# Destination ids by a broadcast DMA of 16-bit rows instead of TensorE's spread, and scores by one product a unit, in a two-layer graph network

## The chip, the cores and the metric

One Trainium2 chip, one core. The metric is the device time of one execution in microseconds (us). The engines are TensorE (PE; its weight loads are listed as PEld), VectorE (DVE), ScalarE (ACT), GpSimd (POOL) and SyncE (SP, which here issues DMAs).

## The reference, cut to what matters

There are N = 12,500 nodes with 128 features, and 212,500 directed edges sorted by destination, with 128 attributes each. Layer 0 is an attention layer of 4 heads of 32:

```
h = x @ W.T
att = leaky_relu(a_src . h[src] + a_dst . h[dst])       # per head
out = segment_sum(att * h[src], dst)                     # then x1 = x + ...
```

Layer 1 takes, for every edge, a product of the concatenation of h[src], h[dst] and the edge's attributes with two weight matrices (one goes through a gate), and sums the gated messages by node. Normalizations by node stand ahead of the layers. The kernel computes both layers in one launch.

## The kernel before, in words

Edges come in G = 208 groups of 1024 (J = 8 units of 128 edges). Edges are sorted by destination, so the destinations of a group lie in a window of 128 nodes that starts at `win[g]`. A group's edge-by-node matching is turned into matrix products by one-hot matrices: `to_edge` (node on the partition, 1024 edges along the row) and `to_node` (edge on the partition, node along the row).

The program has these stages: preparation and node products, the **by-dst loop of layer 0**, node products again, the **by-dst loop of layer 1**, a by-src loop, and the final sums. The two by-dst loops take one group a step, 208 steps each, unrolled by 4 (TensorE) or 8 (VectorE, GpSimd). Each engine runs its own program in a fixed order; semaphores join them. No planner moves anything.

How `to_edge` is made, in both loops: VectorE subtracts the window's start from the group's ids (`rel_b`, bf16, line L1226; `rel`, f32, L1228). TensorE spreads `rel_b` to all partitions by eight products with an identity (`spread_rel`, L673), and VectorE compares the 1024 spread values in PSUM with the partition's number (`by_node`, L1232).

One step of the by-dst loop of layer 0, for group q:

- TensorE (`by_dst_step`, L744): the keys of group q-1 turned over (`turn_keys`, L718 and L719, 16 products), the messages of q-1 summed (`sum_messages`, L730, 16 records), the places of q-2 found (`find_places`, L710 and L711, 16), the destination's scores brought to the edges (L757: 8 units by 3 bf16 parts of the scores, 24 products that accumulate; the semaphore `expanded` at their end), the ids of q+1 spread (L673, 8), and the keys of q-1 matched (`match_keys`, L737 and L740, 10).
- VectorE (`by_dst_step`, L1366): the messages of q-1 (`messages`: the sum of scores `lin` L1351, the slope L1354, the product L1356), the next gather's indices (`next_gather`, L1244), `by_node`, `relative`, the digits of the run lengths (`split_run`, L1337 to L1345, behind a wait for `match_keys` of q-1), the one-hot key (L1252), `to_node` (L1236), then **a wait for `expanded` and for the places**, the place picked (`pick`, L1328, L1331), and the window's sums added (L1364).
- GpSimd: eight indirect gathers of 128 rows each (L558), released by `next_gather`.
- SyncE: one load a group of the window's scores `sdw` (L358), released by `expanded`.

One step of the by-dst loop of layer 1: TensorE turns the edge attributes over (`turn_edges`, L793, 8 records), spreads the next ids (L673, 8), and makes the edge products (`edge_products`, L806 and L808, 32 records); VectorE's step begins with `by_node`, which waits for the spread and for the products that still read the buffer (`z1_up`); ScalarE evicts (L982, L988); GpSimd writes the rows by eight indirect scatters (L576); SyncE loads the window's rows and the edge attributes (L389, L371, L376), released by `z1_up`.

Of the kernel before, what the change touches and what calls it, by code (L numbers as in the profile page):

```python
# [32 lines left out]
I32 = mybir.dt.int32  # L33


def gnn_kernel(nc, x, src, dst, edge_attr, W, a, W_weight, b_weight, W_gate, b_gate, out):
# [24 lines left out]
    with ExitStack() as ctx:  # L61
# [18 lines left out]
        table_b = dram("table_b", [N + P, 2 * F])  # L80
        parts = dram("parts", [(G + 1) * GE, YW])
# [82 lines left out]
        rel_b = sb("rel_b", [P, J], BF16)  # L164
# [11 lines left out]
        spread = ps[:, 0:2, :]  # L176
# [3 lines left out]
        tp = ps[:, 6, :]  # L180
        SCORES = F + J * B
# [20 lines left out]
        def prep_int(k):  # L202
            return rows[:, k].rearrange("p j f -> p (j f)")[:, 0:2 * GE].bitcast(I32).rearrange(
                "p (s e) -> p s e", s=2)

# [33 lines left out]
        rel_up, rel_b_up = sems("rel_up", 2), sems("rel_b_up", 2)  # L239
        spread_up, to_edge_up = sems("spread_up", 2), sems("to_edge_up", 2)  # L240
# [24 lines left out]
        both_in, out_st, both_added = sems("both_in", 6), sems("out_st", 6), sem("both_added")  # L265
        late_added = sem("late_added")
# [28 lines left out]
        def slot_rounds(s, layer):  # L295
            return layer * (T // XU + (1 if s == 0 else 0))

# [3 lines left out]
        def _(sp):  # L301
# [43 lines left out]
            nodes(0)  # L345
            passes = sp.value_load(passes_i[0:1, 0, 2:3], min_val=1, max_val=WINDOWS)
# [33 lines left out]

            for s in range(U):
                load_edges(s, s, GE)
# [8 lines left out]
            def load_part(turn, g, s, n):  # L391
                load_window(turn, g, s)
                load_edges(g, s, n)

            with sp.Fori(0, passes) as w:
# [10 lines left out]
                for s in range(U):  # L406
                    sp.wait_ge(z1_up, 4 * (U * (w * GU + GU) + s + 1))
                    sp.sem_inc(past_waits, 1)
                    load_edges(s, s, GE)
# [3 lines left out]
            for s in range(U):  # L413
                sp.wait_ge(ea_in[s], 32 * (passes * GU + 1))
            sp.sem_inc(past_waits, 1)
# [20 lines left out]
            for k in range(LAST):  # L436
                if k >= 6:
                    sp.wait_ge(out_st[k % 6], 16 * (k // 6))
# [7 lines left out]
            for k in range(6):  # L446
                sp.wait_ge(out_st[k], 16 * len(range(k, LAST, 6)))

        @block.gpsimd
        def _(pool):  # L450
# [95 lines left out]
            for s in range(U):  # L546
                pool.wait_ge(placed[s], 32)
            pool.wait_ge(windows_known, 1)
# [63 lines left out]
        def _(pe):  # L612
# [914 lines left out]
```

## Time and profile before

| what | value |
|---|---|
| time, median of 3 runs (lowest to highest) | 7195.37 us (7190.42 to 7203.55) |
| the profiled execution: its time, its span | 7196.54 us, 7194.9 us |
| mean granted TensorE clock | 0.764 of full speed |
| busy: PE, PEld, DVE, ACT, POOL | 70%, 55%, 45%, 26%, 51% |
| the gathers and scatters of the by-dst loops (L558, L576) | 1664 + 1664 instructions, 801.4 + 797.5 + 1636.7 us busy |

The by-dst loop of layer 0 lies at about 307 to 3392 us, that of layer 1 at about 3520 to 6145 us. A share of busy time is a mean over stages with different limits, so the rows below are cut to stages. The ends of matrix products in the trace are modelled; when a product is done is read from the engine that waits for its semaphore. A releaser is inferred; "remote" stands where none was found in the trace, and since there is one core here it is then the code that tells what was waited for.

### The profile page before, as it was taken

How to read it: one execution, taken by the hardware profiler on the slowest of the kernel's cores; microseconds unless marked ns; L12 is line 12 of the kernel's file. 1: busy time of each engine (PE TensorE's matmuls, PEld its weight loads, DVE VectorE, ACT ScalarE, POOL GpSimd, SP SyncE). 2: the span in 40 equal slices, each digit the busy share in tenths (PEclk: the TensorE clock that was granted, in tenths of full speed). 3: DMA queues.
4: the chain of work that ended last, by engine and by line, in shares of the span. 5: the costliest groups of instructions: out<-in, count | busy, mean ns of one | idle time of the engine just before them, and what ended most of it. 6: DMA issues, size and time to landing. Idle time of an engine off the chain costs nothing.

```text
span 7194.9 us, 127052 instructions
## 1 busy us (share of the span) xinstructions
PE 5016.3 (70%) x37279; PEld 3925.2 (55%) x37279; DVE 3253.2 (45%) x7151; ACT 1841.6 (26%) x3919; POOL 3657.4 (51%) x3902
## 2 busy tenths in 40 slices
PE   4566666666666666665987777777877788788884
PEld 3244444444444544444566666666666666566663
DVE  5555555555454555556521112111211121788885
ACT  3011111111111111112522222222222222555552
POOL 4255555555455555552366666666666666333332
PEclk7666666666666666667988888888888888999997
DMA  4122222222222222222644444444444444899897
GB/s 145 26 50 49 48 49 48 49 48 50 48 49 49 49 48 49 49 49 53 223 137 135 134 138 136 134 134 137 136 134 137 136 134 136 276 270 271 262 270 261
DMA packets 449554, 852.54 MB, mean 118 GB/s; under 512 B 122015, under 2 KB 269013, under 8 KB 449359
## 3 DMA queue, kind: packets, MB, share of 16 engines
q1 hardware_dynamic: 208447, 431.71, 19.9%
q0 software_dynamic: 177280, 379.88, 19.0%
q10 hardware_dynamic: 63792, 40.55, 1.8%
q8 instruction: 13, 0.21, 0.0%
q14 instruction: 22, 0.18, 0.0%
HBM read 551.67 MB, written 306.49 MB: 119 GB/s over the span
## 4 chain that ended last, share of the span: by engine, by line
PE 32%; another core or an unknown queue 21%; DVE 18%; issue 15%; DMA 10%; DVEq 1%; POOLq 1%; SPq 0%; ACT 0%; POOL 0%; ACTq 0%
PE ps L808 12%; PE ps L806 12%; DMA late<-xn 6%; DVE msg L1356 4%; DVE to_node L1236 3%; PE ps L793 3%; DVE hot L1252 3%; DMA x<-xn 2%; PE ps L655 1%; PE ps L673 1%; DVE picked L1328 1%; PE ps L730 1%; DVE run_parts L1340 1%; PE ps L686 1%
## 5 line engine op out<-in xcount | busy, mean ns | idle before, releaser
L576 POOL DMA_INDIRECT parts<-rows,sidx x1664 | 1636.7, 984 | 988.9 <-ACT rows L988 515.1
L1232 DVE TENSOR_SCALAR to_edge<-ps,iota_p 128x1024 bf16<-128x1024 f32 (+1 forms) x417 | 535.4, 1284 | 2084.4 <-remote 1474.8
L806 PE MATMUL ps<-w_edge,gat 128*128 128x256 f32 x3328 | 1136.5, 418 | 243.8 <-issue 235.3
L808 PE MATMUL ps<-nodes_w,to_edge 128*128 128x256 f32 x3328 | 1133.3, 416 | 248.0 <-issue 241.9
L558 POOL DMA_INDIRECT gat<-table,sidx x832 | 801.4, 963 | 868.5 <-DVE sidx L1244 543.0
L558 POOL DMA_INDIRECT rows<-table,sidx x832 | 797.5, 959 | 730.3 <-DVE sidx L1244 486.6
L730 PE MATMUL ps<-msg,to_node 128*128 128x128 f32 x3328 | 761.8, 422 | 428.6 <-DVE msg L1356 421.9
L730 PEld LDWEIGHTS ps<-msg,to_node 128*128 128x128 f32 x3328 | 710.2, 324 | 467.9 <-issue 467.9
L808 PEld LDWEIGHTS ps<-nodes_w,to_edge 128*128 128x128 f32 x3328 | 689.9, 208 | 438.0 <-issue 345.3
L806 PEld LDWEIGHTS ps<-w_edge,gat 128*128 128x128 f32 x3328 | 670.2, 207 | 413.5 <-issue 332.0
L971 ACT ACTIVATE earlier<-ps,less_three 128x512 bf16<-128x512 f32 x416 | 263.2, 683 | 2380.3 <-remote 2308.2
L988 ACT ACTIVATE rows<-ps 128x512 f32<-128x512 f32 x832 | 465.4, 605 | 1382.6 <-PE ps L808 841.7
L1328 DVE TENSOR_TENSOR picked<-ps,hot 128x256 f32<-128x256 f32 x208 | 88.3, 425 | 1376.4 <-remote 1374.1
L719 PE MATMUL ps<-hot 128*128 128x256 bf16 (+7 forms) x1664 | 405.0, 301 | 193.2 <-issue 190.8
L718 PE MATMUL ps<-ident_b,hot 128*128 128x128 bf16 x1664 | 395.4, 285 | 189.2 <-issue 183.6
L1463 DVE TENSOR_TENSOR gat<-ps,rows 128x1024 f32<-128x1024 f32 x416 | 491.9, 1226 | 40.9 <-PE ps L844 40.3
L844 PE MATMUL ps<-nodes_w,to_edge 64*128 64x256 f32 x3328 | 444.0, 409 | 2.6 <-ACT to_edge L1012 2.6
L740 PE MATMUL ps<-hot_t 128*128 128x128 bf16 x1664 | 235.5, 242 | 256.1 <-issue 252.9
L982 ACT ACTIVATE gat<-ps 128x512 f32<-128x512 f32 x416 | 236.1, 610 | 559.4 <-remote 492.4
L719 PEld LDWEIGHTS ps<-hot 128*128 128x128 bf16 x1664 | 209.3, 127 | 294.8 <-issue 285.9
L844 PEld LDWEIGHTS ps<-nodes_w,to_edge 64*128 64x128 f32 x3328 | 326.4, 199 | 73.3 <-issue 36.4
L718 PEld LDWEIGHTS ps<-ident_b,hot 128*128 128x128 bf16 x1664 | 208.7, 127 | 278.6 <-issue 278.4
(214 smaller groups left out, 7079.2 us busy)
## 6 DMA issues: line engine op xcount, KB each, us to landing
rows<-parts SPq DMA_DIRECT2D x208, 1028.0 KB, 6.7
ea<-in_edge_attr SPq DMA_DIRECT2D x422, 256.0 KB
nodes_w<-table_b SPq DMA_DIRECT2D x208, 128.0 KB
parts<-rows,sidx POOLq DMA_INDIRECT x1664
nodes_w<-table_a SPq DMA_DIRECT2D x416, 64.0 KB, 4.5
gat<-table,sidx POOLq DMA_INDIRECT x832
rows<-table,sidx POOLq DMA_INDIRECT x832
x1w<-x ACTq DMA_DIRECT2D x208, 64.0 KB
```

The lines of the kernel that those rows point to most:

```text
L558: nc.gpsimd.indirect_dma_start(out=fetched(s)[:, j * TW:(j + 1) * TW], out_offset=None, in_=table0, in_offset=bass.IndirectOffsetOnAxis(ap ...
L576: nc.gpsimd.indirect_dma_start(out=parts, out_offset=bass.IndirectOffsetOnAxis(ap=sidx[:, s, j:j + 1], axis=0), in_=rows[:, s, j, :], in_o ...
L718: pe.transpose(turned_b[:, j, :], twice, ident_b[:]).then_inc(turned_ps, 1)
L719: mmi = pe.matmul(ps[:, 7, j * B:J * B], twice, hot_j[:, s, j, 2, :].unsqueeze(1).to_broadcast([P, J - j, B]), start=(j == 0), stop=(j == ...
L730: mmi = pe.matmul(out_ps, to_node[:, s % 2, j * P:(j + 1) * P], msg[:, s % 2, j * F:(j + 1) * F], start=(j == 0), stop=(j == J - 1))
L806: pe.matmul(z, eat[:, s % 2, j // 4, (j % 4) * P:(j % 4 + 1) * P], w_edge[:], start=True, stop=False)
L808: mmi = pe.matmul(z, to_edge[:, s % 2, j * P:(j + 1) * P], nodes_w[:, s, :], start=False, stop=True)
L844: mmi = pe.matmul(ps[:, 4 + u // 2 * 2 + a, (u % 2) * 2 * F:(u % 2 + 1) * 2 * F], to_edge[a * H:(a + 1) * H, s % 2, u * P:(u + 1) * P], no ...
L988: nc.scalar.activation(rows[:, s, 2 * k:2 * k + 2, 0:2 * F], ps[:, 4 + k, :].rearrange("p (j f) -> p j f", j=2), ACT.Copy).then_inc(part_u ...
L1232: return nc.vector.tensor_scalar(to, spread.rearrange("p b n -> p (b n)"), iota_p[:], None, ALU.is_equal)
L1356: nc.vector.tensor_tensor(msg[:, s % 2, :].rearrange("p (j h d) -> p j h d", j=J, h=HEADS), row[:, :, 0:F].rearrange("p j (h d) -> p j h d ...
L1463: nc.vector.tensor_tensor(pre[:, s % 2, 4 * h:4 * h + 4, :].rearrange("p (a j) f -> p a j f", a=2), ps[:, 4 + 2 * h:6 + 2 * h, :].rearrang ...
```

## The change

The ids of each group are written in preparation, as 16-bit integers, to a DRAM tensor `dst_rows` (one row of 1024 a group; one copy on VectorE and one store on ScalarE's queue for each of two halves). In both loops SyncE reads one row a group to all 128 partitions (a DMA with a broadcast source, 256 KB written): in layer 0 to two slots in the unused half of `to_edge`, in layer 1 to four slots in buffers that only layer 0 used. `by_node` compares that row with `numbers`, a column a group that holds window start plus partition number, computed once a pass. `spread_rel` and `rel_b` go. The scores take 8 products of 128x12 (all three parts side by side), and VectorE adds the three parts (one `tensor_reduce` ahead of `lin`). The last four steps of layer 1 are peeled. SyncE's layer 0 loop waits for `to_edge` of two groups earlier, so that the window's scores are loaded two steps ahead, not four.

```diff
-            def spread_rel(phase, f):
-                pe.wait_ge(rel_b_up[phase], f)
-                for j in range(J):
-                    mmi = pe.matmul(spread[:, j // 4, (j % 4) * P:(j % 4 + 1) * P],
-                                    rel_b[:, j:j + 1].to_broadcast([P, P]), ident_b[:], start=True, stop=True)
-                mmi.then_inc(spread_up[phase], 1)
...
-                pe.wait_ge(to_edge_up[0], q + 1)
+                pe.wait_ge(to_edge_up[0], q + 3)
                 pe.wait_ge(sdw_in[s], 16 * (turn + 1))
                 for j in range(J):
-                    for k in range(3):
-                        mmi = pe.matmul(ps[:, 4, SCORES + j * HEADS:SCORES + (j + 1) * HEADS], to_edge_b[:, j * P:(j + 1) * P],
-                                        sdw[:, s, k * HEADS:(k + 1) * HEADS], start=(k == 0), stop=(k == 2))
+                    mmi = pe.matmul(ps[:, 4, SCORES + j * 3 * HEADS:SCORES + (j + 1) * 3 * HEADS],
+                                    to_edge_b[:, j * P:(j + 1) * P], sdw[:, s, :], start=True, stop=True)
                 mmi.then_inc(expanded, 1)
-                spread_rel(0, q + w + 2)
...
-            def edge_products(s, q, f, turn):
-                pe.wait_ge(to_edge_up[1], f + 1)
-                spread_rel(1, f + 2)
+            def edge_products(s, q, turn):
+                pe.wait_ge(to_edge_up[1], q + 1)
...
+            def load_ids(at, g, done):
+                sp.dma_start(at, dst_rows[bass.ds(g, 1), :].to_broadcast([P, GE])).then_inc(done, 16)
...
                     for s in range(U):
+                        sp.wait_ge(to_edge_up[0], U * (w * GU + i) + s + 1)
+                        sp.sem_inc(past_waits, 1)
                         sp.wait_ge(expanded, U * (w * GU + i) + s + 1)
                         sp.sem_inc(past_waits, 1)
+                        load_ids(ids0(s % 2), U * i + s, ids0_in[s % 2])
                         first = window_start(U * i + s)
                         sp.dma_start(sdw[:, s, :], score_dst[bass.ds(first, P), :]).then_inc(sdw_in[s], 16)
...
                 load_window(turn, g, s)
+                load_ids(ids1(s), g, ids1_in[s])
                 load_edges(g, s, n)
...
-                nc.vector.tensor_scalar(rel_b[:], ids, win[:, bass.ds(g, 1)], None, ALU.subtract).then_inc(
-                    rel_b_up[phase], 1)
...
-                return nc.vector.tensor_scalar(to, spread.rearrange("p b n -> p (b n)"), iota_p[:],
-                                               None, ALU.is_equal)
+                return nc.vector.tensor_scalar(to, ids, numbers[:, bass.ds(g, 1)], None, ALU.is_equal)
...
-                nc.vector.tensor_tensor(lin[:], ps[:, 4, SCORES:SCORES + J * HEADS].rearrange(
-                    "p (j h) -> p j h", j=J), row[:, :, F:TW], ALU.add).then_inc(dve0, 1)
-                dve.wait_ge(dve0, 2 * q + 1)
+                nc.vector.tensor_reduce(lin[:], ps[:, 4, SCORES:SCORES + J * 3 * HEADS].rearrange(
+                    "p (j k h) -> p j h k", j=J, k=3), AX.X, ALU.add).then_inc(dve0, 1)
+                dve.wait_ge(dve0, 3 * q + 1)
+                nc.vector.tensor_tensor(lin[:], lin[:], row[:, :, F:TW], ALU.add).then_inc(dve0, 1)
```

TensorE's order in the by-dst loop of layer 0, from the last product of the places on. Before:

```order
L711 MATMUL ps<-ones_b,earlier 128x32
L757 MATMUL ps<-sdw,to_edge 128x4 x24
L671 ISA
L673 MATMUL ps<-ident_b,rel_b 128x128 x8
L735 ISA
L737 MATMUL ps<-before_b,ident_b 128x512
L740 MATMUL ps<-hot_t 128x128 x4
```

And now, with the changed kernel's line numbers (L736 is the places' last product, L762 and L765 match the keys):

```order
L736 MATMUL ps<-ones_b,earlier 128x32
L778 REGISTER_ALU
L781 MATMUL ps<-sdw,to_edge 128x12 x8
L760 ISA
L762 MATMUL ps<-before_b,ident_b 128x512
L765 MATMUL ps<-hot_t 128x128 x4
```

Sixteen of the 24 score products and the eight spread products are gone; the keys' match follows the scores directly. A full step went from 90 records to 66, by the counts given above (each f32 product is two records).

VectorE's order in the same loop, from the message chain to `relative`. Before:

```order
L1364 TENSOR_TENSOR x1o<-ps,x1w 128x128
L1351 TENSOR_TENSOR lin<-ps,gat 128x32
L1353 ISA
L1354 SCALAR_TENSOR_TENSOR ps<-lin 128x32
L1355 REGISTER_ALU
L1356 TENSOR_TENSOR msg<-gat,ps 128x1024
L1244 COPY sidx<-src_i 128x8
L1375 ISA
L1232 TENSOR_SCALAR to_edge<-ps,iota_p 128x1024
L1226 TENSOR_SCALAR rel_b<-dstf,win 128x8
L1228 TENSOR_SCALAR rel<-dstf,win 128x8
```

And now (`span` is the buffer that `numbers` names):

```order
L1392 TENSOR_TENSOR x1o<-ps,x1w 128x128
L1377 TENSOR_REDUCE lin<-ps 128x32
L1379 ISA
L1380 TENSOR_TENSOR lin<-lin,gat 128x32
L1381 REGISTER_ALU
L1382 SCALAR_TENSOR_TENSOR ps<-lin 128x32
L1383 REGISTER_ALU
L1384 TENSOR_TENSOR msg<-gat,ps 128x1024
L1270 COPY sidx<-src_i 128x8
L1403 ISA
L1259 TENSOR_SCALAR to_edge<-to_edge,span 128x1024
L1255 TENSOR_SCALAR rel<-dstf,win 128x8
```

One reduction comes into the chain ahead of the messages, `rel_b` leaves, and `by_node` reads its ids from SBUF (the upper half of `to_edge`) and not from PSUM.

## Rows read from the trace of the kernel before

**Rows 1.** View by windows, core 0; busy us, granted clock (PEclk), DMA share.
```profile
core 0: us, PE busy (x) PEld busy (x) DVE busy (x) ACT busy (x) POOL busy (x), PEclk, DMA share, GB/s
307.00:3336.00 3029.00, 1864.42 (x18040) 1486.44 (x18041) 1549.07 (x3209) 470.24 (x801) 1537.67 (x1600) 0.63 0.21 49
3336.00:3392.00 56.00, 41.30 (x630) 38.47 (x630) 53.15 (x112) 16.62 (x29) 0.00 (x0) 0.91 0.06 17
3520.00:6145.00 2625.00, 2075.06 (x9985) 1667.92 (x9982) 507.02 (x1876) 677.16 (x1253) 1636.53 (x1664) 0.85 0.45 135
```

**Rows 2.** Waits of 307 to 3336 us: who waited for what, us in total, times, longest.
```profile
DVE picked L1328 <- remote: 1374.1, 198, 7.4
```

**Rows 3.** Timeline, VectorE, one step under gathers: start, us, instruction, [idle before it].
```profile
2017.42 0.42 DVE L1328 TENSOR_TENSOR picked<-ps,hot 128x256 f32<-128x256 f32 x1 [7.16 <-remote]
2018.00 0.42 DVE L1331 TENSOR_REDUCE pos<-picked 128x256 f32 x1 [0.15 <-DVE picked L1328]
...
2018.98 1.22 DVE L1356 TENSOR_TENSOR msg<-gat,ps 128x1024 f32<-128x1024 f32 x1
...
2020.49 1.28 DVE L1232 TENSOR_SCALAR to_edge<-ps,iota_p 128x1024 bf16<-128x1024 f32 x1
...
2021.82 0.46 DVE L1228 TENSOR_SCALAR rel<-dstf,win 128x8 f32 x1
...
2032.72 0.42 DVE L1328 TENSOR_TENSOR picked<-ps,hot 128x256 f32<-128x256 f32 x1 [7.15 <-remote]
```

**Rows 4.** Timeline, GpSimd, the eight gathers of one step: the first and the last.
```profile
2006.03 0.95 POOL L558 DMA_INDIRECT gat<-table,sidx  x1 [5.61 <-DVE sidx L1244]
...
2014.93 0.95 POOL L558 DMA_INDIRECT gat<-table,sidx  x1 [0.30 <-issue]
```

**Rows 5.** Timeline, TensorE, the same step, from its score products to the pick.
```profile
2008.84 0.74 PE L757 MATMUL ps<-sdw,to_edge 128*128 128x4 bf16 x24
...
2017.42 0.28 PE L719 MATMUL ps<-hot 128*128 128x96 bf16 x1
```

**Rows 6.** Timeline, one step behind the last gather: VectorE's messages and `rel`, TensorE's spread.
```profile
3342.72 1.22 DVE L1356 TENSOR_TENSOR msg<-gat,ps 128x1024 f32<-128x1024 f32 x1
...
3345.56 0.22 DVE L1228 TENSOR_SCALAR rel<-dstf,win 128x8 f32 x1
...
3346.93 0.46 PEld L673 LDWEIGHTS ps<-ident_b,rel_b 128*128 128x128 bf16 x8
...
3350.77 1.22 DVE L1356 TENSOR_TENSOR msg<-gat,ps 128x1024 f32<-128x1024 f32 x1
```

**Rows 7.** Timeline, a step at the turn of a loop: second and last gather, and VectorE.
```profile
1254.87 0.95 POOL L558 DMA_INDIRECT rows<-table,sidx  x1 [1.13 <-issue]
...
1262.00 0.42 DVE L1328 TENSOR_TENSOR picked<-ps,hot 128x256 f32<-128x256 f32 x1 [4.97 <-remote]
1262.40 0.95 POOL L558 DMA_INDIRECT rows<-table,sidx  x1 [0.30 <-issue]
```

**Rows 8.** Timeline, the loop's start, VectorE and the last of 16 gathers in a row.
```profile
313.05 1.22 DVE L1356 TENSOR_TENSOR msg<-gat,ps 128x1024 f32<-128x1024 f32 x1
...
335.42 0.94 POOL L558 DMA_INDIRECT gat<-table,sidx  x1 [0.30 <-issue]
339.45 0.42 DVE L1337 TENSOR_TENSOR run<-ps,run 128x256 int32<-128x256 f32 x1 [14.33 <-remote]
...
344.42 1.22 DVE L1356 TENSOR_TENSOR msg<-gat,ps 128x1024 f32<-128x1024 f32 x1
```

**Rows 9.** Waits of 3520 to 6145 us (the by-dst loop of layer 1).
```profile
DVE to_edge L1232 <- remote: 1474.8, 117, 21.1
...
DVE to_edge L1232 <- PE ps L673: 252.9, 73, 9.0
```

**Rows 10.** Timeline, SyncE's DMA issues for one group under scatters, first and last.
```profile
4614.91 0.00 SPq L389 DMA_DIRECT2D nodes_w<-table_b  x1
...
4620.01 0.00 SPq L376 DMA_DIRECT2D ea<-in_edge_attr  x1
```

More of the change, by code:

```diff
@@ L180, in gnn_kernel @@
         tp = ps[:, 6, :]
+        numbers = span
         SCORES = F + J * B
@@ L446, in _ @@
             for k in range(6):
-                sp.wait_ge(out_st[k], 16 * len(range(k, LAST, 6)))
+                sp.wait_ge(out_st[k], 16 * len(range(k, LAST, 6)) + loaded(k))
         @block.gpsimd
@@ L893, in _ @@
             act.wait_ge(consts, N_CONST)
+            for k in range(len(CH)):
+                act.wait_ge(short_up, k + 1)
+                act.dma_start(dst_rows[k * P:(k + 1) * P, :], short_ids(k)).then_inc(ids_stored, 16)
             def root(n, s):
@@ L1413, in _, with numbers_step @@
                 pick(U - 1, q - 1, G - 1)
-                dve.wait_ge(spread_up[0], (w + 1) * (G + 1))
             nodes(1)
             link(nc.vector.tensor_copy(start[:], base[:]))
+            def numbers_step(s, q, g, turn, last):
+                at = rel[:, s, :]
+                dve.wait_ge(rel_up[1], q + 1)
+                nc.vector.tensor_scalar(above[:], at, 0.0, None, ALU.is_ge).then_inc(dve1, 1)
+                dve.wait_ge(to_edge_up[1], q + 1)
+                nc.vector.tensor_tensor(shift[:], pos[:, bass.ds(g, 1), :].rearrange("p g j -> p (g j)"),
+                                        dump_k[:], ALU.subtract).then_inc(dve1, 1)
+                if not last:
+                    relative(1, dst_of(g + 1), g + 1, s + 1)
+                dve.wait_ge(dve1, 4 * q + 1)
+                nc.vector.scalar_tensor_tensor(inside[:], at, float(P), above[:], ALU.is_lt, ALU.mult).then_inc(dve1, 1)
+                dve.wait_ge(dve1, 4 * q + 3)
+                nc.vector.tensor_tensor(shift[:], shift[:], inside[:], ALU.mult).then_inc(dve1, 1)
+                dve.wait_ge(placed[s], 16 * J * turn + 32)
+                nc.vector.tensor_copy(rows[:, s, :, 2 * F:2 * F + 1].rearrange("p j o -> p (j o)"),
+                                      srcf[:, bass.ds(g, 1), :].rearrange("p g j -> p (g j)"))
+                dve.wait_ge(dve1, 4 * q + 4)
+                nc.vector.tensor_tensor(sidx[:, s, :], shift[:], dump[:], ALU.add).then_inc(sidx_up, 1)
+                if not last:
+                    dve.wait_ge(ids1_in[(s + 1) % U], 16 * ((turn + 1 if s == U - 1 else turn) + 1))
+                    dve.wait_ge(z1_up, 4 * U + 4 * q)
+                    by_node(to_edge[:, (s + 1) % 2, :], ids1((s + 1) % U), g + 1).then_inc(to_edge_up[1], 1)
             with dve.Fori(0, passes) as w:
@@ L1421, in _ @@
                 relative(1, dst_of(0), 0, 0)
-                dve.wait_ge(spread_up[1], w * G + w + 1)
-                by_node(to_edge[:, 0, :]).then_inc(to_edge_up[1], 1)
+                dve.wait_ge(ids1_in[0], 16 * (w * GU + 1))
+                by_node(to_edge[:, 0, :], ids1(0), 0).then_inc(to_edge_up[1], 1)
                 dve.wait_ge(nodes_done, 2)
-                with dve.Fori(0, GU) as i:
+                with dve.Fori(0, GU - 1) as i:
                     turn = dve.snap(w * GU + i)
@@ L1444, in _ @@
[L1444 to L1450 removed]
+                        numbers_step(s, U * turn + s, U * i + s, turn, False)
@@ L1452, in compare @@
+                turn = dve.snap(w * GU + GU - 1)
+                for s in range(U):
+                    numbers_step(s, U * turn + s, G - U + s, turn, s == U - 1)
             def compare(s, q, turn):
```

82 lines of the change are left out of this document (40 added, 42 removed).

## The prediction

> **What bounds the kernel now.** I read the windows first, to have one limit at a time. Layer 0's by-dst loop takes 3029 us for 1600 gathers, that is 200 steps of eight, 15.15 us a step; VectorE is busy for 1549 of it and GpSimd for 1538, so neither fills it [rows 1]. Then I asked what waits longest: VectorE, ahead of its pick, for something that the trace names "remote", 1374.1 us in 198 waits, 6.9 a step [rows 2]. In the code this wait is for `expanded` (the scores) and for the places. The timeline of one step shows it: the pick starts at 2017.42 and the next at 2032.72, 15.30 later, after 7.15 of idle time [rows 3].
>
> TensorE's records do not explain this wait. The 24 score products are recorded at 2008.84 and take 0.74 us, yet the pick is released only at 2017.42 [rows 5]. What lies between are the gathers, from 2006.03 to 2015.88 (9.85 us) [rows 4]. The stretch behind the last gather is the control: the same step with no gather beside it has its message products 8.05 us apart, with no idle time that counts (VectorE 53.15 of 56 us) [rows 1, 6]. So while GpSimd issues indirect DMAs, TensorE's work is acknowledged late. The granted clock is 0.63 in the one stretch and 0.91 in the other [rows 1], far too little for a factor of ten.
>
> How fast does TensorE get on under gathers? From the score products' record to the pick, 8.58 us went by: if the 24 of them took all of it, one costs 0.36 us [rows 5]. By the records in the same stretch, 24 score, 8 spread, 10 match and 12 turning products started in these 8.58 us, 0.16 each: the rows are the first and the last of these 54, and the order of the step gives those between [rows 5].
>
> **The change part by part, layer 0.** A step goes from 90 records to 66.
>
> Scores: 8 products in place of 24, at 0.16 to 0.36 us: 1.3 to 2.9 us in place of 8.58. VectorE's wait of 7.15 would fall by 5.7 or more. Reduction: one more instruction in the chain that follows, so on the path; it costs between nothing and the 0.42 us of the nearest reduction, over 256 elements [rows 3]. I take 0.24 for 96 elements, over half of it, as not all of an instruction's time shrinks with its elements. Chain alone: 15.15 - 5.7 + 0.24 = 9.7 us. But then GpSimd is the limit: eight gathers at (2014.93 - 2006.03) / 7 = 1.27 us are 10.2 us [rows 4]. And TensorE's remaining products must be done somewhere too, so I make its budget. At 0.36 us, the 9.85 us of gathers let 27 records pass; the other 63 of 90 pass in the 5.3 us without gathers, 0.084 each; the step behind the last gather agrees (90 in 8.05, at most 0.089 each) [rows 4, 6]. For 66 records: 27 under the gathers, 39 at 0.089 = 3.5 us without, or 13.3 us a step. At 0.16 us 61 pass under the gathers and 5 remain: 10.3 us. Between these I take **12.6 us**, nearer to the slow end, as 0.36 is measured by a wait and 0.16 only by records. That is 3029 - 200 x 12.6 = **509 us less** (bounds by the two ends: 369 to 969 less).
>
> Spread: its products stand behind the scores, so they count in the budget only. `rel_b` (8 elements, as `rel`, 0.22 us) leaves VectorE, and `by_node` (1.28 us) changes its source [rows 3, 6]; both lie ahead of the idle 7.15 us of VectorE and are worth nothing while more than about 1 us of that wait is left, as it is at 12.6. The seven steps behind the last gather, bound by VectorE, gain less than 1 us each: nothing. The broadcast DMA brings 256 KB a step; the DMA engines are 21% busy [rows 1], and the row is asked for two steps (25 us) ahead. The scores' load, now two steps ahead and not four, has the same cover; it is 3 KB. If SyncE fell behind, `by_node` would wait, and behind it on VectorE the whole step.
>
> **Layer 1.** It takes 2625 us, 12.62 a step; GpSimd is busy for 1636.5, TensorE for 2075 [rows 1]. VectorE's `by_node` waits for the spread for 252.9 us by name and 1474.8 by "remote" [rows 9]; most of that is idle time off the path, since `by_node` runs one group ahead. What surely goes is TensorE's time for eight spread products: 0.46 us where nothing disturbs [rows 6], times 208 is **96 us less**. At most it is the named wait, 253 us; at least nothing, if the scatters hide it. SyncE issues one more DMA a group. Under scatters the issues of one group lie at 4614.91 to 4620.01, three in 5.1 us [rows 10], so a fourth adds some 2.5; SyncE stays under the step of 12.6, and the loads lead by four groups: nothing.
>
> **Preparation.** Two more copies of 1024 elements on VectorE at the 1.28 us of a pass of that length [rows 3]: +3 us; the stores and GpSimd's wait for them lie beside the histogram.
>
> Sum: 7196.5 - 509 - 96 + 3 = **6594.5 us** for the profiled execution, which stood 1.2 us above the median of the runs; against the median 6593.
>
> **The rivals.**
>
> *TensorE keeps up and GpSimd sets the pace.* For it: at 0.16 us a record the budget gives 10.3. Against it: a run of gathers without a gap is where TensorE fell far behind (below). With 10.8 us a step: 3029 - 2160 = 869 less, 96 in layer 1: 6234 us.
>
> *The release comes when the gathers end, however many products there are.* For it: in the full steps the pick comes 2.5 us after the last gather starts (2014.93 to 2017.42) [rows 4, 5]. Against it: where the program of GpSimd turns round, a gap of 1.13 us ahead of the second gather was enough for the pick to start at 1262.00, before the last gather at 1262.40 [rows 7]; the wait was 4.97 there. If it holds, layer 0 only gains the reduction, 200 x 0.24 = 48 us, layer 1 loses its 96: 7196.5 + 48 - 96 + 3, about 7150 us.
>
> *VectorE and GpSimd get in each other's way.* `by_node` now has both its ends in SBUF. The trace has such an instruction: `rel`, 8 elements from SBUF to SBUF, takes 0.46 us beside the gathers and 0.22 behind the last of them [rows 3, 6]. By that 0.24 alone, 408 steps would lose 98 us. But `by_node` is far longer, and if half of its 1.28 us is lost to the gathers and scatters in each of 408 steps, that is 261 us, on the path since GpSimd sets the gap: 6593 + 261 = 6854 us. The Trainium skill, page "SBUF — State Buffer", section "Who interferes with whom", has it that a VectorE instruction in a two-port mode, which `tensor_scalar` can enter with source and destination in SBUF, locks GpSimd out until it ends, and the other way round; by that the lost time would be the whole of one of the two. The trace's longer `rel` agrees with it, the price for 1024 elements is in no row of this kernel.
>
> *Slower: the gathers close up, and TensorE's last products come late.* With scores early, VectorE hands GpSimd the next indices before its eight gathers are done. The loop's start shows what 16 in a row do: the last one starts at 335.42, and VectorE stood for 14.33 us until 339.45, ahead of `split_run`, for the keys' match that stands behind the scores on TensorE; the two steps from 313.05 to 344.42 took 31.37 us, 15.7 each [rows 8]. It decides when the gap between two sets of gathers falls under the 3 us or so that the remaining products need, and gathers then come in sixteens. The price is 200 x 15.7 - 3029 = 111, plus 48 for the reduction, with nothing won in layer 1, whose scatters come in sixteens already: 7196.5 + 111 + 48, about 7355 us. Against it: in such a state TensorE gets a gap by itself, as VectorE has to wait.
>
> **How the numbers follow.** What a measurement of this kernel can tell from no change is about 0.2%, 14 us. Chances: my forecast 0.42 (6400 to 6830); GpSimd's pace 0.13; the two engines in each other's way 0.10; release at the gathers' end 0.20; closed-up gathers 0.15. The first three are faster; of the release at the gathers' end, 45 us under the median, I count 0.13 as faster, 0.04 as the same and 0.03 as slower. So faster 0.78, same 0.04, slower 0.18. The range goes from 6200, which takes in most of the fast rival, to 7260, which leaves out over half of the slow one.
>
> **What would show it.** Right: VectorE's wait ahead of the pick falls from 6.9 us a step to 2 to 4, the gathers leave a gap of 2 to 3 us between sets, and layer 0's loop takes about 2520 us. GpSimd's pace: gaps of under 1 us. Wrong: the pick still comes 2.5 us after the last gather's start; or the long wait stands ahead of `split_run`; or `by_node` waits for its ids; or gathers get longer than 0.95 us while `by_node` runs. In layer 1, a step that is not shorter than 12.6 us would say that the spread was hidden there.

## The result, and the profile after

The changed kernel takes 6968.41 us (median of 8 runs, 6952.42 to 6987.35); the kernel before took 7193.38 us beside it (8 runs). The ratio is 0.9687, 95% interval 0.9673 to 0.9700: 225 us less, where 600 were forecast. The profiled execution has a span of 6964.5 us and a mean granted clock of 0.786.

Where the time went, stage by stage. The ends of the stages are those of single instructions in the two traces: the first and the last message product of layer 0, the last scatter of layer 1.

| stage | before, us | after, us | difference | forecast |
|---|---|---|---|---|
| up to the first message product | 314.3 | 318.5 | +4.2 | +3 |
| layer 0's by-dst loop | 3077.9 | 2863.7 | -214.2 | -509 |
| node products and layer 1's by-dst loop | 2753.0 | 2740.6 | -12.4 | -96 |
| the rest | 1049.8 | 1041.7 | -8.1 | 0 |

The view by windows of the changed kernel, layer 0's loop first; it answers to [rows 1]:

```profile
core 0: us, PE busy (x) PEld busy (x) DVE busy (x) ACT busy (x) POOL busy (x), PEclk, DMA share, GB/s
318.00:3182.00 2864.00, 1448.39 (x13646) 1241.21 (x13646) 1474.34 (x3311) 494.45 (x829) 1518.90 (x1600) 0.69 0.29 71
3182.00:5923.00 2741.00, 2144.43 (x8678) 1657.49 (x8678) 458.05 (x2083) 765.18 (x1457) 1690.31 (x1714) 0.84 0.55 162
```

1600 gathers still take 1519 us of GpSimd, but the stretch is 165 us shorter than the window of before (3029 us), and that window was cut at the last gather, not at the last message. TensorE's records are 13,646 where they were 18,040, and its clock rose from 0.63 to 0.69. The waits of that stretch, which answer to [rows 2]:

```profile
DVE picked L1354 <- remote: 943.4, 173, 8.0
DVE run L1363 <- remote: 325.7, 32, 17.7
```

The wait ahead of the pick fell from 1374.1 to 943.4 us, 5.5 us each over 173 waits, that is 4.7 a step over 200 steps, not the 2 to 4 that the forecast wanted. And a wait is new: ahead of `split_run` (L1363), 325.7 us in only 32 waits, up to 17.7 us long. The distribution of the steps (from one message product to the next) says what these are: 65 of the 207 steps take 12.3 to 13.0 us, 63 take 13.6 to 16.0, 22 take over 18, and most of the steps ahead of those about 10. Here are three steps in a row on VectorE: the message products end them, the pick stands in the middle.

```profile
1738.37 1.22 DVE L1384 TENSOR_TENSOR msg<-rows,ps 128x1024 f32<-128x1024 f32 x1
...
1749.25 0.42 DVE L1354 TENSOR_TENSOR picked<-ps,hot 128x256 f32<-128x256 f32 x1 [5.12 <-remote]
...
1751.08 1.22 DVE L1384 TENSOR_TENSOR msg<-rows,ps 128x1024 f32<-128x1024 f32 x1
...
1759.05 0.42 DVE L1354 TENSOR_TENSOR picked<-ps,hot 128x256 f32<-128x256 f32 x1 [2.20 <-remote]
...
1761.09 1.22 DVE L1384 TENSOR_TENSOR msg<-rows,ps 128x1024 f32<-128x1024 f32 x1
...
1777.02 0.42 DVE L1363 TENSOR_TENSOR run<-ps,run 128x256 int32<-128x256 f32 x1 [13.65 <-remote]
...
1782.42 1.22 DVE L1384 TENSOR_TENSOR msg<-gat,ps 128x1024 f32<-128x1024 f32 x1
```

From 1738.37 to 1751.08 is a step of 12.71 us, the one that was forecast for all. The next, to 1761.09, takes 10.01; the third, to 1782.42, takes 21.33, with 13.65 us of idle time ahead of `split_run`. GpSimd in the same stretch:

```profile
1749.46 0.95 POOL L590 DMA_INDIRECT rows<-table,sidx  x1 [0.30 <-issue]
1753.44 0.95 POOL L590 DMA_INDIRECT rows<-table,sidx  x1 [3.02 <-DVE sidx L1270]
1755.52 0.95 POOL L590 DMA_INDIRECT rows<-table,sidx  x1 [1.13 <-issue]
...
1763.05 0.99 POOL L590 DMA_INDIRECT rows<-table,sidx  x1 [0.30 <-DVE sidx L1270]
...
1773.12 0.94 POOL L590 DMA_INDIRECT rows<-table,sidx  x1 [0.30 <-issue]
1784.81 0.95 POOL L590 DMA_INDIRECT gat<-table,sidx  x1 [10.74 <-DVE sidx L1270]
```

The first row is the last gather of the step of 12.71 us. The pick of that step starts 0.21 us ahead of it, so the release did not wait for the gathers' end there, and the second rival is out for such steps. The second row is the first gather of the 10 us step. GpSimd's loop turns round behind it (1.13 us of idle time ahead of the second), as in [rows 7], and that gap lets TensorE get ahead, so the pick comes at 1759.05, after 2.20 us only. VectorE releases the next set while one gather of the old set is still to come; from 1755.52 to 1773.12 GpSimd issues 15 gathers with no gap but the usual 0.30 us, and then it idles for 10.74 us. The pair costs 31.34 us. This is the fourth rival, with its price (31.37 us in [rows 8]), but not in every pair of steps: 20 of the 22 long steps stand at the loop's turn.

The pairs are not all of it. Against 12.6 us a step, 292 us are missing over 200 steps: the 22 pairs account for 134 of them, the 63 steps of 13.6 to 16.0 us for 128, the others for 30. By the semaphores' times in this trace, the counts that `turn_keys` brings come 1.4 us or more behind the start of the message product in 51 of the 63, and in 57 of the 65 steps of 12.3 to 13.0 us, the good ones, they are there within 0.2 us of it or before. The 16 products of the places then come 4.4 us behind the sum of the messages (median), in the good steps 2.9 us. This looks like work carried over from the step before; no run tries it, and why the 63 steps are longer is not shown.

Layer 1, the costliest groups of the page; the row answers to L576 in the profile before (1636.7 us busy, 984 ns each, 988.9 us idle ahead):

```profile
L608 POOL DMA_INDIRECT parts<-rows,sidx x1664 | 1663.7, 1000 | 944.4 <-issue 525.6
```

The idle time ahead of the scatters fell by 44.5 us, and the scatters themselves got longer by 16 ns each, 27.0 us in all. What the spread gave back was lost in part to longer scatters.

### The profile page after: what moved, and what is told of

It reads as the page before. It is cut to its first block, busy times and chain, and to the rows that moved or that the text cites. A ratio compares the mean times of both kernels' runs of the same rounds, so it can differ in the third digit from the quotient of the medians.

```text
span 6964.5 us, 115188 instructions
## 1 busy us (share of the span) xinstructions
PE 4519.7 (65%) x30607; PEld 3575.3 (51%) x30607; DVE 2990.5 (43%) x6943; ACT 1862.8 (27%) x3919; POOL 3666.6 (53%) x3902
## 4 chain that ended last, share of the span: by engine, by line
PE 32%; another core or an unknown queue 21%; DVE 18%; issue 16%; DMA 10%; DVEq 1%; POOLq 1%; ACT 1%; POOL 0%; SPq 0%; ACTq 0%
PE ps L829 11%; PE ps L827 11%; DMA late<-xn 6%; DVE msg L1384 4%; PE ps L815 3%; DVE to_node L1262 3%; DVE hot L1278 2%; PE ps L755 2%; PE ps L687 1%; DVE picked L1354 1%; DMA later<-xn 1%; DVE run_parts L1366 1%; DMA x<-xn 1%; PE ps L711 1%
## 5 line engine op out<-in xcount | busy, mean ns | idle before, releaser
L608 POOL DMA_INDIRECT parts<-rows,sidx x1664 | 1663.7, 1000 | 944.4 <-issue 525.6
L755 PE MATMUL ps<-msg,to_node 128*128 128x128 f32 x3328 | 735.5, 408 | 929.8 <-DVE msg L1384 826.5
L755 PEld LDWEIGHTS ps<-msg,to_node 128*128 128x128 f32 x3328 | 681.7, 311 | 976.0 <-issue 975.9
L1259 DVE TENSOR_SCALAR to_edge<-key,span 128x1024 f32<-128x1024 int16 x104 | 80.4, 773 | 1119.5 <-remote 695.1
L1259 DVE TENSOR_SCALAR to_edge<-hot_t,span 128x1024 f32<-128x1024 int16 x104 | 79.9, 768 | 1064.3 <-remote 579.3
L1354 DVE TENSOR_TENSOR picked<-ps,hot 128x256 f32<-128x256 f32 x208 | 88.1, 424 | 954.2 <-remote 943.4
L744 PE MATMUL ps<-hot 128*128 128x256 bf16 (+7 forms) x1664 | 286.6, 241 | 145.5 <-issue 144.4
L988 ACT ACTIVATE hot_t<-ps 128x512 bf16<-128x512 bf16 x416 | 225.8, 594 | 554.3 <-remote 233.6
L743 PE MATMUL ps<-ident_b,hot 128*128 128x128 bf16 x1664 | 290.7, 233 | 118.4 <-issue 116.2
L876 PE MATMUL ps<-msg,to_node 128*64 128x128 f32 x3328 | 238.1, 287 | 131.6 <-ACT xn L1048 131.0
```

Of the source, the lines that this page charges most:

```text
L608: nc.gpsimd.indirect_dma_start(out=parts, out_offset=bass.IndirectOffsetOnAxis(ap=sidx[:, s, j:j + 1], axis=0), in_=rows[:, s, j, :], in_o ...
L743: pe.transpose(turned_b[:, j, :], twice, ident_b[:]).then_inc(turned_ps, 1)
L744: mmi = pe.matmul(ps[:, 7, j * B:J * B], twice, hot_j[:, s, j, 2, :].unsqueeze(1).to_broadcast([P, J - j, B]), start=(j == 0), stop=(j == ...
L755: mmi = pe.matmul(out_ps, to_node[:, s % 2, j * P:(j + 1) * P], msg[:, s % 2, j * F:(j + 1) * F], start=(j == 0), stop=(j == J - 1))
```

## The experiments

Each kernel was timed beside the kernel before on the same chip. The chips are not all alike: beside e9 to e11, which share one, the kernel before took 7289 us, beside the others 7191 to 7208. So the ratio counts, and a difference of some tens of us between stretches can be the chip's (e1 to e4 share one, e5 to e8 another, e13 and e14 a third). Even the ratio is not safe across chips: e9 has layer 0 as in the change, and it took 3035 us there on its chip, where the change took 2864 (one execution each). "Layer 0" and "layer 1" (with the node products ahead of it) are as in the table above, from one profiled execution; "long steps" are those over 18 us, of 207.

| run | median us | ratio to before | layer 0, us | long steps | layer 1, us |
|---|---|---|---|---|---|
| before | 7193 | 1 | 3078 | 1 | 2753 |
| the change | 6968 | 0.9687 (0.9673 to 0.9700) | 2864 | 22 | 2741 |
| e1, scores only | 7207 | 1.0017 (1.0002 to 1.0033) | 3117 | 97 | 2753 |
| e2, ids only | 7189 | 0.9996 (0.9985 to 1.0007) | 3095 | 1 | 2728 |
| e3, gate on the counts | 6825 | 0.9497 (0.9474 to 0.9520) | 2710 | 35 | 2732 |
| e4, no ids loaded in layer 1 | 6968 | 0.9689 (0.9668 to 0.9709) | 2875 | 24 | 2716 |
| e5, gate on the scores | 6654 | 0.9232 (0.9216 to 0.9248) | 2562 | 0 | 2732 |
| e6, idle products | 7056 | 0.9781 (0.9757 to 0.9805) | 2923 | 37 | 2776 |
| e7, four of eight gathers | 6148 | one run | 2040 | 0 | 2735 |
| e8, narrow scores, fewer products | 6901 | one run | 2873 | 24 | 2654 |
| e9, short by_node in layer 1 | 7154 | one run | 3035 | 26 | 2755 |
| e10, gate on the sum | 6828 | 0.9356 (0.9339 to 0.9374) | 2697 | 26 | 2761 |
| e11, before with the gate | 6817 | 0.9351 (0.9335 to 0.9367) | 2679 | 0 | 2778 |
| e12, idle products awaited | 7028 | 0.9762 (0.9739 to 0.9784) | 2920 | 29 | 2731 |
| e13, the same and slow by_node | 7187 | 0.9984 (0.9971 to 0.9997) | 3081 | 97 | 2729 |
| e14, slow by_node | 7084 | 0.9831 (0.9807 to 0.9855) | 3030 | 89 | 2733 |

### The two halves of the change, each alone (e1, e2)

e1 is the kernel before with the score products and the sum of the change; e2 the changed kernel with the 24 score products of before.

```diff
-                    for k in range(3):
-                        mmi = pe.matmul(ps[:, 4, SCORES + j * HEADS:SCORES + (j + 1) * HEADS], to_edge_b[:, j * P:(j + 1) * P],
-                                        sdw[:, s, k * HEADS:(k + 1) * HEADS], start=(k == 0), stop=(k == 2))
+                    mmi = pe.matmul(ps[:, 4, SCORES + j * 3 * HEADS:SCORES + (j + 1) * 3 * HEADS],
+                                    to_edge_b[:, j * P:(j + 1) * P], sdw[:, s, :], start=True, stop=True)
```

> The kernel before with the scores by 8 products and the reduction; ids still spread by TensorE. Theory 'rate' (under gathers TensorE gets one record acknowledged per 0.36 us, so 8 score products take 2.85 us in place of over 7.15): the pick comes before the gathers end in most steps, and layer 0 gets most of what the whole change brought there (214 us); with 8 records more in the queue than the changed kernel, 100 to 214 us, so about 7000 to 7090 us. Rival 'spread' (the time came from the spread's products and semaphore being gone): not faster than 7180 us. Rival 'release at the gathers' end': 7240 us.

> The changed kernel with the scores by 24 products of 128x4 again, ids by DMA. Theory 'rate': 24 products at 0.36 us need 8.6 us, more than is left of the gathers when they start, so the pick waits to the gathers' end as before; layer 0 as before within 30 us, layer 1 as in the changed kernel: 7150 to 7190 us. Rival 'spread': 6970 to 7050 us.

Ids alone bring nothing, as the theory of the rate said (0.9996). But the scores alone bring nothing either, and there the theory missed: 1.0017, layer 0 39 us longer than before. The state of e1 is another one. Its waits in layer 0:

```profile
DVE run L1336 <- remote: 843.0, 94, 14.5
...
DVE picked L1327 <- remote: 151.8, 85, 6.1
```

The wait ahead of the pick, 1374.1 us before, is down to 151.8: the fewer score products do what they were meant to do. In its place stand 94 waits ahead of `split_run`, 843.0 us. VectorE's message products and one of these waits:

```profile
1960.43 1.22 DVE L1357 TENSOR_TENSOR msg<-rows,ps 128x1024 f32<-128x1024 f32 x1
...
1976.01 0.42 DVE L1336 TENSOR_TENSOR run<-ps,run 128x256 int32<-128x256 f32 x1 [9.43 <-remote]
...
1981.36 1.22 DVE L1357 TENSOR_TENSOR msg<-rows,ps 128x1024 f32<-128x1024 f32 x1
...
1991.25 1.22 DVE L1357 TENSOR_TENSOR msg<-rows,ps 128x1024 f32<-128x1024 f32 x1
```

Steps of 20.93 and 9.89 us take turns all through the loop (97 long ones): 30.8 us a pair, 15.4 a step, which is what the kernel before had. So the closed-up gathers, forecast with a chance of 0.15, are what the scores alone run into at almost every second step, and the whole change in 22 steps, nearly all at the loop's turn.

### Gathers kept apart (e3, e5, e10, e11)

GpSimd gets one more wait ahead of a set of gathers, on what TensorE has done; the semaphore's first value and its other waits are moved along. e5:

```diff
                         pool.wait_ge(slot_up, w * G + V * i + s + 1)
                         pool.sem_inc(past_waits, 1)
+                        pool.wait_ge(expanded, w * G + V * i + s + 2)
+                        pool.sem_inc(past_waits, 1)
```

e3 has `counts_ps` there (the end of `turn_keys`), e10 `acc_up` (the end of `sum_messages`); e11 is e5's gate in the kernel before.

> The changed kernel, and GpSimd waits before each set of eight gathers for the counts of the group before (the end of turn_keys on TensorE), which VectorE needs next. Theory 'closed-up gathers': the pairs of steps of 10.0 and 21.3 us at each turn of the loop (31.3 us, 24 or so of them) become about 25 to 26 us; the other steps keep their 12.7 and 14.1, since their counts come before their gathers anyway; layer 0 falls by 100 to 155 us, to 6815 to 6870 us. Rival 'the loop's turn costs this in itself': 6950 to 6985 us. If the gate only moves the gap: 6968 us or above.

> The changed kernel, and GpSimd starts a set of eight gathers only when TensorE has finished the scores of that step (expanded), that is sum, places and scores run before the gathers and not beside them. Theory 'backlog' (what TensorE has still to do when the gathers start is done at 0.36 us a record; 26 records remain here, as many as pass under one set): no step of 20 us is left, VectorE's wait ahead of the pick is gone or short, a step takes 10 us of gathers and 2 to 3 us of the rest: 12 to 13 us each, layer 0 about 2450 to 2650 us, total 6560 to 6760 us. Rival 'a later start of the gathers is only lost time': 6968 us or above.

> The changed kernel, with GpSimd's gate one piece of TensorE's work earlier than in the run gated on the scores: a set of gathers starts when the messages of the step before are summed, and the places (16 records) and the scores (8) are still to be done. Theory 'backlog': 50 records are left for one set of gathers, which lets about 27 pass, so the pick waits under the gathers again: slower than the gate on the scores by 100 us or more (6750 to 6950 us), with steps of over 18 us back. Rival 'any gate that stops the gathers from closing up does, the earlier the better': 6500 to 6640 us.

> The kernel before with the gate on the scores: 24 score products, spread by TensorE. Theory 'backlog': the score products now run outside the gathers, where all 24 take 0.6 us; under the gathers 34 records are left (spread, match, turn), some 7 more than pass, so a step is 0.5 to 1 us longer than the gated changed kernel's 12.4: 6760 to 6870 us, that is better than the change alone by over 100 us. Rival 'the gate needs the change': 7000 to 7200 us.

The gate on the counts wins some 140 us over the change, within its forecast, though by another way than said: long steps are not gone (35), but the steps between them came down to 11 to 13 us. The gate on the scores wins some 320 us over the change, 554 over the kernel before beside it, and is the best version here: no long step, and 196 of 207 take 12.3 to 13.0 us. GpSimd in one of its steps:

```profile
1706.77 0.95 POOL L592 DMA_INDIRECT rows<-table,sidx  x1 [2.39 <-remote]
...
1715.69 0.94 POOL L592 DMA_INDIRECT rows<-table,sidx  x1 [0.30 <-issue]
1719.18 0.94 POOL L592 DMA_INDIRECT gat<-table,sidx  x1 [2.55 <-remote]
```

The set from 1706.77 to the last start at 1715.69 and a gap of 2.55 us: 12.41 us from set to set. So the kernel can hold a step near the forecast's 12.6 us if its gathers are kept from closing up, and the change alone does not keep them. But it is not the forecast's step, nor that of the expectation. VectorE's wait ahead of the pick, expected to be gone or short, is 753.5 us in all, and the pick of this step comes 2.71 us behind the last gather's start:

```profile
DVE picked L1356 <- remote: 753.5, 152, 6.7
```

```profile
1718.40 0.42 DVE L1356 TENSOR_TENSOR picked<-ps,hot 128x256 f32<-128x256 f32 x1 [4.86 <-remote]
```

Over the loop the pick comes 2.74 us behind the last gather's start (median; 2.50 in the kernel before). So the sum, the places and the scores still fall beside a set of gathers, and the places and scores are complete only behind it. What the gate changes is the gap: each set has been released by VectorE a step earlier and starts 0.80 us behind the scores, where in the kernel before it starts 3.93 us behind them, as VectorE's chain stands between. The gap between sets is 2.57 us where it was 5.45 (medians). That the step comes so near to 12.6 is luck.

The gate on the sum, 24 records earlier, brings the long steps back (26) and is slower than the one on the scores: 0.9356 to 0.9232, that is 89 us of 7193, where over 100 were expected. It ran on the slower chip, so the size of that difference is not safe. The long steps and the time speak against "the earlier the better"; that the backlog at 0.36 us a record sets the right place is not shown, as the scores of e5 come behind the gathers. The kernel before with the gate comes to 0.9351, clear of the change's 0.9687 (and 6817 us to the 7154 of e9 on its own chip), and with no long step: in layer 0 most of what can be won comes from the order of gathers and scores, less from the number of products. (Its absolute time fell in the expected range on a chip that is slower by 1.3%; by the ratio it is 6726 us, 34 better than expected.)

### What TensorE's lateness is (e7, e8)

e7 issues four of the eight gathers of a step (the other units keep old rows). e8 leaves out two parts of the scores in layer 0, and the edge attributes' products in layer 1.

```diff
-                        for j in range(J):
+                        for j in range(J // 2):
                             nc.gpsimd.indirect_dma_start(
```

```diff
+                wide = 3 * HEADS if first else HEADS
                 for j in range(J):
-                    mmi = pe.matmul(ps[:, 4, SCORES + j * 3 * HEADS:SCORES + (j + 1) * 3 * HEADS],
-                                    to_edge_b[:, j * P:(j + 1) * P], sdw[:, s, :], start=True, stop=True)
+                    mmi = pe.matmul(ps[:, 4, SCORES + j * 3 * HEADS:SCORES + j * 3 * HEADS + wide],
+                                    to_edge_b[:, j * P:(j + 1) * P], sdw[:, s, 0:wide], start=True, stop=True)
...
-                        pe.matmul(z, eat[:, s % 2, j // 4, (j % 4) * P:(j % 4 + 1) * P], w_edge[:],
-                                  start=True, stop=False)
```

> The changed kernel with four of the eight gathers of a step from the ninth group on (the other four units keep old rows). Theory 'gathers slow TensorE's acknowledgement': with 5 us of gathers a step takes 8 to 9.5 us, TensorE's records are not late outside the gathers, layer 0 takes 1600 to 1950 us: 5800 to 6050 us. Rival 'TensorE's own rate in this loop, its clock or its weight loads': layer 0 over 2400 us, total over 6500 us.

> Two parts left out, in separate stages of the changed kernel: in layer 0 the second and third part of the scores (8 products of 128x4 for 8 of 128x12), in layer 1 the products of the edge attributes with their weights (16 of 32 records). Layer 0: theory 'per record' no change, 2864 us within 40; rival 'per column' at least 150 us less. Layer 1 (2740 us in the changed kernel): theory 'TensorE's backlog at 0.36 us a record': 24 records fit under one set of scatters, gaps close, 2150 to 2350 us; rival 'the gap at the end of the scatters is ScalarE's and GpSimd's own': over 2600 us.

Half of the gathers, and layer 0 takes 2040 us, 9.9 us a step:

```profile
core 0: us, PE busy (x) PEld busy (x) DVE busy (x) ACT busy (x) POOL busy (x), PEclk, DMA share, GB/s
319.00:2359.00 2040.00, 1303.82 (x13646) 1148.71 (x13646) 1472.20 (x3311) 487.24 (x829) 758.51 (x800) 0.78 0.29 73
```

VectorE is busy for 1472 of 2040 us there, TensorE's clock is 0.78. The time is some 100 us over the range that I gave, since the release still waits for the end of the four gathers (a pick at 1349.52, the last gather's start at 1347.51); but the direction leaves no doubt, and "TensorE's own rate" (over 6500 us) is out. Taking away the columns of the scores and not the products changes nothing in layer 0 (2873 to 2864 us): for 4 or 12 columns these products cost the same. The semaphores' times in the trace of the changed kernel give the price: the eight score products are acknowledged 2.84 us after the places, in the step of 12.7 us (6.80 to 9.64 us behind the message) as in that of 14.1 (8.24 to 11.09): 0.36 us each, the slow end of the forecast's two. In e8 it is 2.84 us too (median). In e5, where they come behind the gathers, it is 0.09 us.

In layer 1 the theory of the backlog fell: 16 of 40 records less brought 86 us, not 400 or more. There the gap behind each run of scatters remains, and records count little.

### Why the ids keep the gathers apart in most steps (e6, e12, e13, e14)

e1 and the change differ in the spread alone: in its eight records, in VectorE's wait for it, and in `by_node`, which takes 0.49 us from SBUF in layer 0 and took 1.28 from PSUM. e6 puts eight products into the spread's place with no use and no wait, in both loops; e12 lets VectorE wait for them, in layer 0; e14 makes `by_node` in layer 0 slow; e13 is e12 and e14 together.

```diff
                 mmi.then_inc(expanded, 1)
+                for j in range(J):
+                    mmi = pe.matmul(ps[:, j // 4, (j % 4) * P:(j % 4 + 1) * P], ident_b[:], ident_b[:], start=True, stop=True)
+                mmi.then_inc(idle_up, 1)
...
+                dve.wait_ge(idle_up, q + 1)
-                by_node(to_edge_b, ids0(v % 2), g).then_inc(to_edge_up[0], 1)
+                nc.vector.tensor_tensor(to_edge_b, ids0(v % 2), numbers[:, bass.ds(g, 1)].to_broadcast([P, GE]),
+                                        ALU.is_equal).then_inc(to_edge_up[0], 1)
```

> The changed kernel with eight products of 128x128 put where the spread's products stood, in both loops, into PSUM that nobody reads and with no wait or semaphore: the spread's records alone. Theory 'backlog': these 8 records bring the pairs of 10 and 21 us back in layer 0, as in the run with the scores alone, and layer 0 is 180 to 260 us longer; in layer 1 0 to 40 us: 7140 to 7250 us. Rival 'what counted was the wait for the spread or its semaphore': 6955 to 7000 us.

> The run with idle products, of layer 0 alone, and now VectorE waits for them before by_node of the next group, as it waited for the spread: a wait without data. Open is what makes the scores alone worth nothing (layer 0 3117 us, 97 steps of over 18 us) when the spread's records alone, put back into the changed kernel, cost only 59 us in layer 0 (2923 us, 37 such steps). Theory 'the wait': with by_node behind the spread, a late TensorE delays VectorE, which delays the next scores: over 80 steps of over 18 us, layer 0 3060 to 3140 us, ratio to the kernel before 0.99 to 1.01. Rival 'VectorE's longer chain (by_node 1.28 us in place of 0.49, and rel_b)': 25 to 50 such steps, layer 0 2900 to 2960 us, ratio 0.97 to 0.985.

> Idle products that VectorE waits for, as in the run before, and by_node in layer 0 as a tensor_tensor (both operands as tensors, the same result), which should take about 1.2 us in place of 0.49, near the 1.28 us of the kernel with the scores alone. Theory 'VectorE's longer chain is the rest': 80 steps or more of over 18 us, layer 0 3040 to 3140 us, ratio to the kernel before 0.985 to 1.01. Rival 'it is something else': as without it, layer 0 2900 to 2960 us, 25 to 45 such steps, ratio 0.97 to 0.98.

> The changed kernel with by_node in layer 0 as a tensor_tensor alone (some 1.2 us in place of 0.49), no idle products. In its steps of 12.7 us VectorE has slack ahead of the pick (it waits 943 us there in all), so 0.7 us more should be hidden there: theory 'only TensorE's backlog and the wait count', layer 0 2840 to 2900 us, ratio 0.965 to 0.973. Rival 'VectorE's chain decides when the gathers close up': over 40 steps of over 18 us, layer 0 over 2950 us, ratio over 0.98.

The idle products cost 59 us in layer 0 and 36 in layer 1, 0.0094 of the ratio: less than the theory of the backlog alone gave. The wait for them costs nothing more in layer 0 (2920 us in e12, 2923 in e6): that theory is out. The slow `by_node` by itself brings 89 long steps, and with the idle products the state of e1 is back (97 long steps, 0.9984). The waits and the groups of e14 in layer 0:

```profile
DVE run L1363 <- remote: 1061.9, 97, 16.3
```

```profile
L590 POOL DMA_INDIRECT gat<-table,sidx x800 | 799.6, 1000 | 801.9 <-DVE sidx L1270 473.5 <-issue 328.4
...
L1404 DVE TENSOR_TENSOR to_edge<-to_edge,span 128x1024 bf16<-128x1024 int16 x207 | 254.4, 1229 | 5.0
```

`by_node` took 1229 ns, VectorE's wait moved ahead of `split_run`, 1061.9 us in 97 waits. One thing came with it: the gathers' records grew from 950 to 1000 ns. The Trainium skill, page "SBUF — State Buffer", section "Who interferes with whom", says that a VectorE instruction with two SBUF inputs contends with a GpSimd instruction that reads SBUF; these rows agree: the gathers that ran beside `by_node` took 1.21 us on average. So e14 does not tell the length of `by_node` from its hold on GpSimd. In e1, `by_node` read PSUM, gathers took 956 ns, and the long steps came all the same; the spread's records (e6) and the wait for them (e12) bring only 29 to 37 of its 97. What is shown is that such a `by_node` is enough to bring the long steps back. That its 0.8 us more on VectorE are the reason is the likeliest reading and not shown by itself; by which link they would delay or hasten the next set is open.

### Layer 1's scatters (e4, e9)

e4 loads no new ids in layer 1, e9 compares 32 of 1024 ids.

```diff
-                load_ids(ids1(s), g, ids1_in[s])
+                sp.sem_inc(ids1_in[s], 16)
```

```diff
-                    by_node(to_edge[:, (s + 1) % 2, :], ids1((s + 1) % U), g + 1).then_inc(to_edge_up[1], 1)
+                    by_node(to_edge[:, (s + 1) % 2, 0:32], ids1((s + 1) % U)[:, 0:32], g + 1).then_inc(to_edge_up[1], 1)
```

> The changed kernel, whose layer 1 loads the ids of the first four groups only and compares the later groups with these (the semaphore is raised without a DMA): the price of the broadcast DMA in layer 1. Theory 'the DMA lengthens the scatters' (984 to 1000 ns each, 27 us in all): scatters back at about 984 ns, 6935 to 6950 us. Rival 'VectorE's shorter by_node between SBUF and SBUF lengthens them': scatters stay at 1000 ns, 6960 to 6975 us. Rival 'SyncE's extra issue delays the other loads': more than 30 us faster with scatters unchanged.

> The changed kernel, whose layer 1 compares only 32 of the 1024 ids of a group (the rest of to_edge keeps the first two groups' values). Theory 'VectorE's by_node between SBUF and SBUF lengthens the scatters': 984 ns in the kernel before, 1000 ns with the change and 999 ns without its DMA, so they fall back to 980 to 988 ns. Rival 'something else of the change': 996 to 1002 ns.

Without the DMA the scatters stay at 999 ns and the time at 6968 us: 256 KB a group cost nothing that the total shows (layer 1 alone is 12 to 16 us shorter than in e2 and e3 on the same chip, one execution each). With the short `by_node`:

```profile
L608 POOL DMA_INDIRECT parts<-rows,sidx x1664 | 1636.4, 983 | 986.9 <-issue 531.5 <-ACT rows L1012 455.4
```

983 ns, as before the change. So the third rival, VectorE and GpSimd in each other's way, is there in layer 1, at 27 us and not 130; in layer 0 the gathers got no longer (961 ns before, 950 after). There `by_node` and the gathers seldom meet, as it mostly runs in the gap ahead of the set; in e5 it runs beside gathers in every step and takes 486 ns all the same.

## Why the prediction was wrong

- **What bounds layer 0** was read rightly: the release of the pick, late through the gathers. e7 shows that the gathers are the cause, and e2 that the ids alone change nothing.
- **The price of a record under gathers**, 0.16 to 0.36 us, holds as a range: 0.36 for the scores, and 2.9 us for the 16 products of the places in a good step, 0.18 each. The prediction's own budget gives 13.3 us a step at 0.36; it took 12.6 as a mean of two ends, with no row for that mean.
- **The step that failed: 12.6 us for each of 200 steps.** The budget has TensorE's work flow evenly from step to step. It took 12.6 us as a mean, but that was what a good step takes. Measured: 12.3 to 13.0 in 65 steps, 13.6 to 16.0 in 63, and 22 pairs of 10 and 21 us. Over 200 steps the mean is 14.06 and not 12.6, 292 of the missing 375 us. That is beyond the slow end of the budget too. The pairs make 134 of the 292: the fourth rival described them and their price and was taken as all or nothing, at 0.15; it came true in part, and [rows 7] and [rows 8] had both halves of it: the gap at the loop's turn and what 16 gathers in a row cost. The 63 longer steps make 128, and their cause stays open.
- **Its link was named wrongly**: the wait ahead of `split_run` is for the counts, which `turn_keys` brings, not for the match of the keys; the description of the kernel names the wrong one too.
- **"Worth nothing" for `by_node` and `rel_b`** failed, though VectorE's own wait hides both within a step: with the spread's products and the wait for them back (e12), these two and the way the ids come are what is left to tell e1 from the change, and a slow `by_node` alone closes the gathers up (e14: 0.9831 in place of 0.9687).
- **Layer 1's 96 us** was over-sized: 44.5 us less idle time, 27.0 us longer scatters, 12 us in all (25 between e1 and e2, on one chip). The bound "nothing, if the scatters hide it" was nearer. e8 shows how little a record counts there.
- **The broadcast DMAs, SyncE's extra issue, the scores' shorter lead** were put at nothing. For layer 1 the total bears it out (e4); in layer 0 `by_node` has 4.6 us of idle time ahead of it in all, so its ids were there, and no run takes the rest apart. Preparation cost 4 us.
- **The total** lies between the bounds given because these took in most of a fast rival and part of a slow one; of the 600 us forecast, 225 came.

## What to carry to other kernels

When a loop has two engines that slow each other, a cheaper piece on one of them can let the other one close up and cost what it saved: look for the step in which the queue of the one would fill with no gap, price it, and ask how often it would occur, not whether. An explicit order (here one wait that lets the gathers start behind the scores) was worth more than taking a fourth of the products away, and the two together most. And before an edit is put at nothing because a wait follows it, ask which engine's next piece of work it releases.

## What the runs showed of the hardware

While GpSimd issues indirect DMAs back to back, TensorE's products are acknowledged late: eight score products take 2.84 us, 0.36 each, with 12 columns or with 4 (e8), and 0.09 us behind the gathers (e5). What is left comes almost at once, 2.0 to 3.5 us after the last gather's start (2014.93 to 2017.42 in [rows 4, 5]; 2.0 in e7, 2.7 in e5, 3.5 in e11). Under scatters SyncE's three issues of a group took 5.1 us [rows 10]. VectorE's message product takes 1.22 us beside gathers and without them [rows 3, 6]. What TensorE and SyncE wait for there was not tried.
